# A different order of TensorE's work inside each turn of a conditional low-rank chain

**Profiler page.** How to read it: one execution, slowest core, us unless ns; L and a number is a source line. 1 busy time by engine, 2 the same in 40 slices (tenths; PEclk the granted TensorE clock), 3 DMA queues, 4 the chain that set the end, 5 groups by cost and what they waited for, 6 DMA issues and landing times.

```text
span 187.1 us, 6474 instructions
## 1 busy us (share of the span) xinstructions
PE 173.7 (93%) x2368; PEld 132.5 (71%) x2368; DVE 85.0 (45%) x201; ACT 59.5 (32%) x116; POOL 90.9 (49%) x195
## 2 busy tenths in 40 slices
PE   6659989979699999999999999999999999999991
PEld 6447848557578868768786886878687777868570
DVE  4067475645885707433560653356073431505101
ACT  2063564230613234118023411802250270324101
POOL 2323749503447428737852873785298162527000
PEclk9966999999999999999999999999999999999999
DMA  3699911010370309733850972394085339008222
GB/s 96 220 373 364 287 32 63 26 25 0 80 258 29 124 5 237 241 117 134 283 171 0 265 220 105 116 335 137 0 288 190 113 86 353 10 4 260 81 112 112
DMA packets 16546, 27.83 MB, mean 149 GB/s; under 512 B 4370, under 2 KB 4370, under 8 KB 16530
## 3 DMA queue, kind: packets, MB, share of 16 engines
q1 hardware_dynamic: 13648, 22.32, 35.0%
q0 software_dynamic: 2304, 5.25, 10.7%
q10 hardware_dynamic: 578, 0.07, 0.2%
HBM read 18.85 MB, written 8.78 MB: 148 GB/s over the span
## 4 chain that ended last, share of the span: by engine, by line
PE 85%; DMA 7%; DVE 2%; issue 2%; ACT 1%; SPq 1%; POOL 1%; POOLq 0%; DVEq 0%
PE o_ps L727 59%; PE y_ps L727 12%; PE z_ps L727 7%; PE p_ps L727 4%; DMA w_sb<-in_L_cond_W_dram 4%; DMA v_sel<-v_table,v_rows 3%; PE y_ps L739 1%; SPq L232 1%; ACT g L386 1%; DVE g L550 1%; PE y_ps L776 1%; DVE u0T L550 0%; DVE wb L555 0%; DVE o_sb L711 0%; ACT u0T L386 0%
## 5 line engine op out<-in xcount | busy, mean ns | idle before, releaser
L727 PE MATMUL o_ps<-g,yy 128*128 128x512 f32 x384 | 92.5, 395 | 0.4 <-DMA v_sel<-v_table,v_rows 0.4
L727 PEld LDWEIGHTS o_ps<-g,yy 128*128 128x128 f32 x384 | 70.8, 188 | 16.2 <-issue 0.8
L628 DVE COPY y_all<-y_ps 128x512 f32<-128x512 f32 x32 | 20.6, 685 | 54.3 <-PE y_ps L727 54.2
L332 POOL COPY u_sel<-u_tab 128x64 f32 x128 | 34.3, 306 | 20.2 <-issue 12.8
L313 POOL DMA_INDIRECT w_all<-in_L_cond_weights_dram,w_rows x32 | 31.6, 986 | 11.1 <-issue 8.1
L322 POOL DMA_INDIRECT v_sel<-v_table,v_rows x16 | 15.3, 959 | 36.0 <-PE o_ps L727 33.0
L455 ACT ACTIVATE o_sb<-o_ps 128x512 f32<-128x512 f32 x30 | 15.7, 603 | 39.0 <-PE o_ps L727 39.0
L436 ACT ACTIVATE yy<-y_all 128x512 fp32r<-128x512 f32 x32 | 19.5, 632 | 15.3 <-DVE y_all L628 15.3
L635 DVE TENSOR_TENSOR yy<-y_all,yy 128x512 fp32r<-128x512 f32 x32 | 21.3, 708 | 4.3 <-ACT yy L436 4.0
L727 PE MATMUL y_ps<-p_now,x_raw 64*64 64x64 f32 x1024 | 19.6, 222 | 0.0
L727 PEld LDWEIGHTS y_ps<-p_now,x_raw 64*64 64x64 f32 x1024 | 17.4, 134 | 1.7 <-issue 0.4
(11 more groups left out here) (121 smaller groups left out, 123.4 us busy)
## 6 DMA issues: line engine op xcount, KB each, us to landing
x_raw<-in_x_dram SPq DMA_DIRECT2D x16, 512.0 KB, 4.8
out_dram<-o_sb SPq DMA_DIRECT2D x14, 512.0 KB, 4.0
w_sb<-in_L_cond_W_dram SPq DMA_DIRECT2D x4, 256.0 KB, 5.7
wb_sb<-in_L_cond_W_base_dram SPq DMA_DIRECT2D x4, 256.0 KB, 7.5
wp_sb<-in_L_cond_Wp_dram SPq DMA_DIRECT2D x2, 512.0 KB, 8.3
wt_sb<-in_L_cond_Wt_dram SPq DMA_DIRECT2D x1, 1024.0 KB, 9.7
out_dram<-o_sb SPq DMA_DIRECT2D x4, 256.0 KB, 2.2
w_all<-in_L_cond_weights_dram,w_rows POOLq DMA_INDIRECT x32, 2.7
```

The costliest lines, as they stand in the source:

```text
L332: nc.gpsimd.tensor_copy(u_sel[u % 2][:, :, b, RANK * part:RANK * part + RANK], u_tab[:, :, bass.ds(e, 1), :].rearrange("p k a r -> p k (a r)")
L628: nc.vector.tensor_copy(y_all[u % 2][:, :, :].rearrange("p k (b t) -> p b k t", b=2), y_of(u)).then_inc(yf_set, 1)
L727: return nc.tensor.matmul(dst, lhsT, rhs, start=start, stop=stop)
```

**Starting point.**

| what | value |
|---|---|
| median of 3 runs | 187.64 us (187.51 to 187.97) |
| the profiled execution, its own time | 188.8 us |
| its span | 187.1 us |
| PE busy | 173.7 us (93%) |
| DVE / ACT / POOL busy | 85.0 / 59.5 / 90.9 us |
| PE's share of the chain that ended last | 85% |
| of it o_ps, y_ps, z_ps, p_ps at L727 | 59%, 12%, 7%, 4% |
| mean granted TensorE clock over the span | 0.982 |

**Computes.**

```python
# layer 0: low-rank, one of 4 adapters for each batch element
x = x + (x @ W_base.T + ((x @ Wt.T @ A[e0].T) @ B_w[e0].T) @ Wp.T * scaling[e0])
# layer 1: low-rank, one of 8 adapters
x = x + (x @ W.T + (x @ A1[e1].T) @ B1[e1].T * scalings[e1])
# layers 2 and 3: a 64x64 matrix over the sequence, one of 8 and one of 200
x = x + einsum('bct,bcd->bdt', x, weights2[e2])
x = x + einsum('bct,bcd->bdt', x, weights3[e3])
```

**Modification.** In a turn TensorE now runs z of pairs 0 and 1 with the tokens, o of pair 0, y of pairs 2 and 3, o of pair 1, z of pairs 2 and 3, o of pair 2, y of pairs 0 and 1 of the next turn, o of pair 3, and then V. The same matmuls are issued as before. The waits of y move inside the o before it, ahead of its last matmul. Finished banks of pairs 1 and 3 are copied out by VectorE and those of pairs 0 and 2 by ScalarE, in every turn and not only in the last; VectorE's order is copies out, y of pairs 2 and 3, `place_w2`, y of the next turn's pairs 0 and 1, `add_w3`.

```diff
--- before.py
+++ after.py
@@ -173,7 +173,7 @@
         z_done, z_set = sem("z_done"), sem("z_set")
         v_in = sem("v_in")
         v_done = sem("v_done")
-        o_done, o_set, o_last = sem("o_done"), sem("o_set"), sem("o_last")
+        o_done, o_set, o_set_dve = sem("o_done"), sem("o_set"), sem("o_set_dve")
         o_out = [sem(f"o_out{h}") for h in range(2)]
 
         x_rows = x.rearrange("(n b) s d -> n (b s) d", b=2).rearrange("n p d -> p n d")
@@ -251,15 +251,13 @@
                              x_rows[:, bass.ds(QUAD * i + 2 * h, 2), :]).then_inc(x_in[h], 16)
 
             def store_last(u):
-                if u % 2 == 0:
-                    sp.wait_ge(o_set, QUAD * (QUADS - 1) + u // 2 + 1)
-                else:
-                    sp.wait_ge(o_last, u // 2 + 1)
+                sp.wait_ge(o_set if u % 2 == 0 else o_set_dve, 2 * (QUADS - 1) + u // 2 + 1)
                 sp.dma_start(out_rows[:, PAIRS - QUAD + u, :], o_sb[:, u, :]).then_inc(o_out[u // 2], 16)
 
             def store(i, h):
 
-                sp.wait_ge(o_set, QUAD * i + 2 * h + 2)
+                sp.wait_ge(o_set, 2 * i + h + 1)
+                sp.wait_ge(o_set_dve, 2 * i + h + 1)
                 sp.dma_start(out_rows[:, bass.ds(QUAD * i + 2 * h, 2), :],
                              o_sb[:, 2 * h:2 * h + 2, :]).then_inc(o_out[h], 16)
 
@@ -454,17 +452,20 @@
                 wait(act, o_out[u // 2], 16 * i)
                 nc.scalar.activation(o_sb[:, u, :], o_ps[u][:, :], ACT.Copy).then_inc(o_set, 1)
 
-            def half(i, h, more=True, copies=True):
-                to, part = next_half(i, h)
-                if h == 0 and copies:
-                    for u in range(QUAD):
+            def turn(i, first=False):
+                if not first:
+                    for u in (0, 2):
                         copy_out(i - 1, u)
-                copy_z(i, h)
-                if more:
-                    if h == 0:
-                        copy_p(i + 1)
-                    for u in range(2 * part, 2 * part + 2):
-                        high_y(to, u)
+                copy_z(i, 0)
+                if not first:
+                    copy_p(i + 1)
+                for u in range(2, QUAD):
+                    high_y(i, u)
+                copy_z(i, 1)
+                if first:
+                    copy_p(1)
+                for u in range(2):
+                    high_y(i + 1, u)
 
             read("u0", u_tab[:, :, 0:E0, :].rearrange("p k e r -> p k (e r)"),
                  bank_of("u0")[:, 0:KC * R0].rearrange("p (k r) -> p k r", k=KC))
@@ -473,15 +474,15 @@
                 read(f"g01_{t}", g01[:, 0, t, :], bank_of(f"g01_{t}"))
             for u in range(2):
                 high_y(0, u)
-            for h in range(2):
-                half(0, h, copies=False)
+            turn(0, first=True)
             with act.Fori(1, QUADS - 1) as i:
-                for h in range(2):
-                    half(i, h)
-            half(QUADS - 1, 0, more=False)
+                turn(i)
+            for u in (0, 2):
+                copy_out(QUADS - 2, u)
+            copy_z(QUADS - 1, 0)
             for u in range(2, QUAD):
                 high_y(QUADS - 1, u)
-            half(QUADS - 1, 1, more=False)
+            copy_z(QUADS - 1, 1)
             for u in (0, 2):
                 copy_out(QUADS - 1, u, QUAD if u < 2 else 2 * QUAD)
 
@@ -662,15 +663,29 @@
                                               w2T[rows, bass.ds(g, 1), :].rearrange("p a c -> p (a c)")
                                               ).then_inc(w2_placed, 1)
 
-            def half(i, h, ahead=True, more=True):
-                to, part = next_half(i, h)
+            def copy_out(i, u, done=2 * QUAD):
+                dve.wait_ge(v_done, 2 * QUAD * i + done)
+
+                wait(dve, o_out[u // 2], 16 * i)
+                nc.vector.tensor_copy(o_sb[:, u, :], o_ps[u][:, :]).then_inc(o_set_dve, 1)
+
+            def pass_y(i, h):
+                for u in range(2 * h, 2 * h + 2):
+                    copy_y(i, u)
+                for u in range(2 * h, 2 * h + 2):
+                    low_y(i, u)
+
+            def turn(i, first=False, ahead=True, more=True):
+                if not first:
+                    for u in (1, 3):
+                        copy_out(i - 1, u)
+                pass_y(i, 1)
+                if ahead:
+                    place_w2(i + 2)
                 if more:
-                    for u in range(2 * part, 2 * part + 2):
-                        copy_y(to, u)
-                    for u in range(2 * part, 2 * part + 2):
-                        low_y(to, u)
+                    pass_y(i + 1, 0)
                 if ahead:
-                    (place_w2, add_w3)[h](i + 2)
+                    add_w3(i + 2)
 
             add_w3(0)
             dve.wait_ge(setup_dve, DVE_DONE["w2T"])
@@ -686,29 +701,16 @@
             find_v_rows()
             for t in range(KC):
                 read_low(f"g01_{t}", g01[:, 1, t, :], bank_of(f"g01_{t}"), g01[:, 0, t, :])
-            for u in range(2):
-                copy_y(0, u)
-            for u in range(2):
-                low_y(0, u)
+            pass_y(0, 0)
             add_w3(1)
             place_w2(1)
-            for u in range(2, QUAD):
-                copy_y(0, u)
-            for u in range(2, QUAD):
-                low_y(0, u)
-            place_w2(2)
-            half(0, 1)
+            turn(0, first=True)
             with dve.Fori(1, QUADS - 2) as i:
-                for h in range(2):
-                    half(i, h)
-            for h in range(2):
-                half(QUADS - 2, h, ahead=False)
-            for h in range(2):
-                half(QUADS - 1, h, ahead=False, more=h == 0)
+                turn(i)
+            turn(QUADS - 2, ahead=False)
+            turn(QUADS - 1, ahead=False, more=False)
             for u in (1, 3):
-                dve.wait_ge(v_done, 2 * QUAD * (QUADS - 1) + 2 * (u + 1))
-                dve.wait_ge(o_out[u // 2], 16 * (QUADS - 1))
-                nc.vector.tensor_copy(o_sb[:, u, :], o_ps[u][:, :]).then_inc(o_last, 1)
+                copy_out(QUADS - 1, u, 2 * (u + 1))
 
         @block.tensor
         def _(pe):
@@ -864,17 +866,21 @@
                                           True, True)
                     last.then_inc(y_done, 1)
 
-            def apply(i, u, closing=0):
-                wait(pe, o_set, QUAD * (i - 1) + u + 1)
+            def apply(i, u, ready=None):
+
+                wait(pe, o_set if u % 2 == 0 else o_set_dve, 2 * (i - 1) + u // 2 + 1)
                 pe.wait_ge(yl_set, QUAD * i + u + 1)
                 for k in range(KC):
                     mm(o_ps[u][:, :], yy[u][:, k, 0, :], g01[:, 0, k, :], k == 0, False)
                     mm(o_ps[u][:, :], yy[u][:, k, 0, :], g01[:, 1, k, :], False, False)
-                    if k == KC - 1 and closing:
-                        pe.wait_ge(z_set, 2 * i + closing)
-                        pe.wait_ge(v_in, 16 * 2 * (i + 1))
+                    if k == KC - 1 and ready is not None:
+                        ready()
                     last = mm(o_ps[u][:, :], yy[u][:, k, 1, :], g01[:, 0, k, :], False, False)
                 last.then_inc(o_done, 1)
+
+            def close_ready(i, h):
+                pe.wait_ge(z_set, 2 * i + h + 1)
+                pe.wait_ge(v_in, 16 * 2 * (i + 1))
 
             def close(us):
 
@@ -883,40 +889,43 @@
                         rows, to = z_rows(u, b), slice(SEQ * b, SEQ * b + SEQ)
                         mm(o_ps[u][to, :], z[rows, u // 2, :], v_sel[rows, u // 2, :], False, True).then_inc(v_done, 1)
 
-            def half(i, h, first=False, last=False):
-                to, part = next_half(i, h)
-                more = not (last and h == 1)
+            def reduce_ready(i, h):
                 pe.wait_ge(yf_set, QUAD * i + 2 * h + 2)
                 pe.wait_ge(u_placed, 4 * (QUAD * i + 2 * h + 2))
-                if more:
-                    mix_ready(to, part)
-                if h == 0 and not first and not last:
-                    token_ready(i + 1)
                 wait(pe, z_set, 2 * i + h)
+
+            def reduce(h):
+
                 for k in range(KC):
                     for u in range(2 * h, 2 * h + 2):
                         for b in range(2):
                             done = mm(z_ps[z_rows(u, b), 0:SEQ], u_sel[u % 2][:, k, b, :],
                                       y_all[u % 2][:, k, SEQ * b:SEQ * b + SEQ], k == 0, k == KC - 1)
                 done.then_inc(z_done, 1)
-                if more:
-                    mix(part)
-                if h == 0 and not first and not last:
+
+            def turn(i, first=False, last=False):
+                reduce_ready(i, 0)
+                if not first and not last:
+                    token_ready(i + 1)
+                reduce(0)
+                if not first and not last:
                     token_mix(i + 1)
-                apply(i, 2 * h)
```

(34 more changed lines are left out.)

**After the run.** The kernel now needs 1.7% more time.

The changed kernel takes 191.51 us (median of 10 runs, 191.09 to 192.19) against 188.31 us for the kernel before in the same sessions (10 runs, 187.51 to 189.44). The ratio is 1.0173 with a 95% interval of 1.0145 to 1.0201, so 3.2 us slower (2.7 to 3.8).

A forecast was written before the change was run, and what follows sets the result against it. The prediction took TensorE to bound the kernel in the turns, with no wait to lose. It added 1.6 us for extra burst edges to 187.6 us, forecasting 189.2 us, from 185.6 to 192.4 us.

The forecast's parts named there:

- TensorE has no wait to lose: In the turns: TensorE busy 12.78 of 12.80 us at clock 1.00, so moving its matmuls only adds edges.
- The term that was too small: At the edges of long o bursts: 0.1 us for an entry and exit together, 1.6 us over 8 turns.
- The count of edges: Long o bursts on TensorE: four a turn instead of two, so two more entries and exits in each of 8 turns.
- The copies are worth nothing: Copies moved from ScalarE to VectorE: off the path, both engines have room, so no time gained by themselves.
- The shorter margin of pair 0: Pair 0's o starts 1.1 us after V; its bank copy, 0.60 us plus two handovers, should just fit.
- The first and last turns keep their sums: At both ends of the kernel: the first and last turns stay as long as before, no term added.
- The rival, short bursts that find their weights ready: After long o bursts: a third of 1.2 us idle weight loading a turn returns, giving 184.4 us; chance of faster 0.27.

**Why the prediction was right, and which term was too small.**

**The direction and the main cause.** The bursts of 128x512 matmuls are o, the dense product; z, y, the tokens and V are the work on smaller tiles between them. The prediction said that TensorE has no wait to lose, so that splitting its work could only add edges. That is the main cause, and it is shown. A long burst of 128x512 matmuls costs 0.229 us for each matmul and 0.20 us once: bursts of 24, 12 and 6 took 5.70, 2.95 and 1.59 us. In six of the eight turns the change makes four of two, 0.40 us a turn by that price, and these six took 100.91 us and not 98.57, 0.39 us more each. Inside one of them TensorE was busy all the time at a granted clock of 1.00. In the first turn it makes four of three (0.20 us) and adds a wait of 0.15 us. Thirteen times 0.20 us and this wait are 2.75 us; the seven turns ahead of the last took 117.87 us and not 115.15, 2.72 us more. With the new order alone and all copies on ScalarE the kernel took 191.50 us, the time of the full change (191.51). Put into the old order, one 64x64 matmul in the middle of each of 15 long bursts brought 7 us.

**The term that was too small.** The prediction put an entry and exit together at 0.1 us and got 1.6 us for 16 of them. Measured, it is 0.20 us. Inside the changed kernel's burst from 123.66 us the second matmul starts at 124.00, 0.34 us after the first, or 0.11 over the pitch; in the burst before it the last one starts at 122.25 and y at 122.57, 0.32 us on, or 0.09 over. For the 14 long bursts that are really added this gives 2.8 us, where 3.2 us (2.7 to 3.8) were timed. The time missed by 2.3 us (191.5 against 189.2 us): 1.6 us because the loss was 3.2 and not 1.6 us, and 0.7 us because the kernel before took 188.31 us in the longer series and not the 187.64 us that the sum began with. Two durations of the profile before could have given the price. In its first turn the tokens split a long burst into two that take 2.95 us each from start to start; the middle turns have the 24 in about 5.70 us.

These pieces of the chain of waits of the kernel before hold both forms of the burst (start us, us, what; the 40 are a burst of 24 and V's 16):

```profile
53.23 2.95 PE o_ps L727 x12
56.18 0.61 PE p_ps L727 x16
56.79 2.95 PE o_ps L727 x12
59.74 0.58 PE z_ps L727 x32
60.32 1.09 PE y_ps L727 x64
61.41 6.71 PE o_ps L727 x40
...
152.65 5.66 PE o_ps L727 x24
```

**The count of edges.** It was said that two more bursts a turn pay, over eight turns. The first turn had three long bursts already, and the last turn, where no y is made for a next one, gets three of two. So 14 long bursts are added and not 16. The short bursts gave no extra loss here, although a burst of y has a fixed price of its own, 0.15 us. It paid it before, too, next to z, whose tiles have another form: in the first turn before, y took 1.09 us from its start to that of o behind z (60.32 to 61.41), and now it takes 1.09 us between two long bursts. Where z, y and tokens together took 2.33 us (68.06 to 70.39), z and tokens now take 1.20 and y 1.09 us. Only when the y bursts were cut as well did their price appear: six long bursts a turn and twice as many y bursts cost 5.65 us more than four.

**The copies are worth nothing.** Right, as far as it can be seen: moved alone, without the order, they gave 188.78 us against 188.52 us, a ratio of 1.0008 (0.9981 to 1.0035).

**The shorter margin of pair 0.** It was said that pair 0's o, which now starts right after z and the tokens, would just find its bank copied, and that the chains that make y's parts fit too. It did in the six turns with tokens ahead of o, where the profile has no such wait. It didn't in the two without: the first turn waits 0.15 us for VectorE's low part of y, the last one 0.35 us for ScalarE's copy.

**The first and last turns keep their sums.** Wrong for the first, which is 0.38 us longer (16.58 us from z to z, then 16.96). For the last the sum came out (16.65 and 16.64 us), but by an exchange that the prediction didn't name. Its additional long burst costs 0.20 us, what follows z starts 1.00 us behind it and not 0.59, and its second long burst takes 3.08 us and not 2.95, in all 0.74 us more. Before, it had waits that are gone: y took 1.26 us and not 1.09, and the long burst that held the 0.40 us for gathered rows 6.30 us and not 5.70, in all 0.77 us. That these nearly cancel is luck.

**The rival, short bursts that find their weights ready.** It was said that idle time of the weight loads could come back if short bursts behind a long one find everything ready. None came back; more of it came. Ahead of z it is about 0.6 us a time as before, and ahead of each y burst, where z's loads had run into y's without a gap, it is now 0.35 us. The Trainium skill says in TensorEngine Tiling (Array Packing), Key Properties, that a change of tiling mode makes TensorE drain. The traces agree in part: ahead of a 64x64 matmul behind a long burst the weight loads stood idle 0.35 us and the exit cost 0.09 us, ahead of a full-array one neither was there. Between z and y, whose tiles differ too (128x32 and 64x64 of the array), the weight loads run on without such a gap (0.7 us of idle time in eight y bursts before). And there is a part that this rule doesn't cover: a float32 matmul on the full array, without a change of form, still cost 0.24 us a place, and an fp32r one of 64 columns 0.12 us, their own time included. So the price of a split is measured, and what makes it up is only partly known.

**What stays open.** How the part that is there without a change of form divides between the change of type, the second record of a float32 matmul and its shortness was not separated. The two profiled spans differ by 2.2 us and the medians by 3.2 us. The profiled execution before (188.8 us) lies 0.5 us above its median and the one after (191.1 us) 0.4 us below, and in the latter the setup was 0.5 us shorter; what moves the setup between executions wasn't looked into.

**What to carry to other kernels.**

Where TensorE is the bound and never waits, count its bursts: a burst of long full-array matmuls between small tiles has a fixed price (here 0.20 us), so small work belongs together, in as few bursts as the dependences allow. A burst of y had 0.15 us of its own, which it paid next to z as well as next to o; it is saved only by keeping work of the same form in one piece. To price a split ahead of time, compare in the profile one burst with two of half the length, start to start; here the first turn of the kernel before held the other form. Count bursts turn by turn, the first and last ones by themselves. By these prices splitting pays only where it removes a longer wait, and no run here had such a wait to remove.

**What the runs showed of the hardware.**

- A single 64x64 float32 matmul (two records) amid 24 long ones costs 0.45 us in the trace and 0.47 us timed, far more than its share in a burst of them, where 32 records more took 0.47 us. On the full array in float32 it costs 0.24 to 0.27 us, in the type of the long ones 0.12 to 0.15 us.
- The busy share doesn't show any of it: TensorE reads 16.42 us busy in a turn of 16.42 us before, and 16.81 of 16.81 us after, for the same matmuls. Only starts do.
- The exit from a long burst leaves the weight loads idle 0.35 us when the tile form changes, the one behind V's matmuls 0.81 us. From z to y, also a change of form, no such gap stands in the traces.
